# Expert tiles of 128 rows instead of 256, written out without a loop, in a decoder layer with eight experts

## The chip, the cores and the metric

The kernel runs on one core of a Trainium2 chip. The metric is the device time of one launch in microseconds. TensorE (PE) multiplies, VectorE (DVE) and ScalarE (ACT) work on tiles, GpSimd (POOL) does elementwise work and issues the indirect DMAs, SyncE (SP) issues the other DMAs. Each engine works through its own instruction stream; semaphores tie them.

## The reference

A decoder layer on x of 16 x 128 rows of 256 features, in float32:

```python
x = _layernorm(x + _L0_attn_ref(x, ...))           # linear attention, 16 heads
x = _layernorm(x + _L0_xattn_ref(x, ctx, ctx, ...))  # cross attention
x = _layernorm(x + _L0_ffn_ref(x, ...))            # 8 experts, 2 chosen for each row

def _L0_ffn_ref(x, wg1, bg1, wg2, w_in, w_out):    # E, H, K = 8, 512, 2
    g = gelu(xt @ wg1 + bg1, approximate=False)
    probs = softmax(g @ wg2)
    top_vals, top_idx = top_k(probs, K)
    gates = zeros_like(probs).at[arange(n)[:, None], top_idx].set(top_vals)
    h = gelu(einsum('nd,edh->enh', xt, w_in), approximate=False)
    o = einsum('enh,ehd->end', h, w_out)
    return einsum('ne,end->nd', gates, o)
```

The reference computes all experts for every row and multiplies most by zero. The kernel computes the two chosen ones: 2 x 2048 = 4096 pairs of a row and a choice.

## The kernel before, in words

**Attention stage** (to about 261 us of the span). The 16 batch entries of 128 rows go through a software pipeline; `pipeline` (L299) writes eight passes out and loops over the rest. Its third norm gives X2, one tile of 128 x 256 per entry, which SyncE stores to the DRAM table x2d twice, once for each choice (L366, L367). Meanwhile the experts' weights come in, and ScalarE and VectorE split each into two f16 parts, EW (L659, L671, L885, L970).

**Routing** (to about 295 us). VectorE makes the softmax, the two best experts and a slot for each pair. Pairs of one expert stand together, and each expert's pairs are padded to whole tiles of TW rows. MAXT is the greatest number of tiles there can be. Two small matrix products give a table `home` (for each slot the row of x2d that it takes, or a spare row of zeros) and `gate`; `texp` (L965) says for each tile which expert it belongs to.

**Expert stage**, 23 tiles of TW = 256 rows, in two halves of 128. Tile t passes through:
- `gather` (L502): POOL, two indirect DMAs, rows of x2d to TX, four tiles deep;
- `tile_turn` (L1321): PE transposes the four 128x128 pieces into a bank; ACT copies them as f16 (`tile_high`, L674), DVE subtracts to get the low part (`tile_low`, L973);
- `up` (L1336): 24 matmuls by `split3` (L288): high x high, high x low, low x high, for two chunks of features and four of hidden units. The weights stand in the array, the 256 rows stream: 128x256 f16;
- `hidden` (L680): ACT takes Gelu of two banks, 128x512 each; `split_hidden` (L980): DVE rounds to f16 (HH) and subtracts (HL), each twice;
- `down` (L1348): 24 matmuls, 12 for each half. The hidden parts stand in the array, 256 columns of the expert's w_out stream;
- `gated` (L689): ACT scales each half with its gate to Y; `put` (L512): POOL, two indirect DMAs, Y to the DRAM table `parts`.

The expert of a tile is a register: `expert_of` (L1333) loads it from texp. Weights of `up` and `down` are slices of EW at that register, so PE's sequencer computes addresses in the stream. PE's order is turn(t+2), up(t+1), down(t); the number for the tile after next is loaded behind the first quarter of `down` (L1361). The tiles are in rounds of TR = 4: one round written out, a loop `Fori` over four rounds with waits against registers, and three last tiles written out (L1372 to L1384).

**Last stage.** SyncE loads all of x2d's first half to rows_all beside the start of the expert stage (L377), and after the last put both halves of `parts` in four groups (L386). POOL adds the first part (L534), DVE the second (L1015), DVE takes the statistics (L1017 to L1022), POOL the power -1/2 (L538, L541), DVE the shift (L1009), ACT scales (L719), SyncE stores (L391). All are in groups of GT = 4 entries.

Of the kernel before, what the change touches and what calls it, by code (L numbers as in the profile page):

```python
# [36 lines left out]
P = 128  # L37
# [25 lines left out]
def decoder_layer(nc, x, ctx, wpack, rows, vecs, wg1, bg1, wg2, w_in, w_out, out):  # L63
# [3 lines left out]
    with es:  # L67
# [97 lines left out]
        spare_i = sb("spare_i", [P, MAXC], mybir.dt.int32)  # L165
        spare_f = sb("spare_f", [P, MAXC])
# [23 lines left out]
        table = sb("table", [P, MAXC])  # L190
        home = sb("home", [P, MAXC], mybir.dt.int32)
        gate = sb("gate", [P, MAXC])
        passed = sb("passed", [P, MAXI * TR, NE])
        texp_f = sb("texp_f", [P, MAXI * TR])
        texp = sb("texp", [P, MAXI * TR], mybir.dt.int32)
# [4 lines left out]

        TX = [sb(f"TX{k}", [P, HALVES, D]) for k in range(TR)]
        TXh = [t[:].bitcast(f16).rearrange("p (c t) -> p c t", c=KC) for t in (QS[0], QS[1])]
        TXl = [t[:].bitcast(f16).rearrange("p (c t) -> p c t", c=KC) for t in (XB[0], XB[1])]
        HF = [scratch[:, 1024 * k:1024 * k + 1024].rearrange("p (h t) -> p h t", h=HC) for k in range(2)]
        HH = [t[:].bitcast(f16).rearrange("p (h t) -> p h t", h=HC) for t in QV]
        HL = [t[:].rearrange("p k d -> p (k d)").bitcast(f16).rearrange("p (h t) -> p h t", h=HC) for t in R]
        Y = [t[:].rearrange("p c t -> p (c t)").rearrange("p (f d) -> p f d", f=HALVES) for t in QKT]

        HOT = [weights[:, 2048 * k:2048 * k + 2048].rearrange("p (b t) -> p b t", b=NB) for k in range(2)]
        COLS = rows_all[:].rearrange("p b d -> p (b d)")[:, 0:2 * NB * 2 * MAXC]\  # L210
            .rearrange("p (k b v c) -> p k b v c", k=2, b=NB, v=2)
        HOTC = scratch[:, 0:2 * NB * MAXC].rearrange("p (k b c) -> p k b c", k=2, b=NB)
        gate_v = gate[:].rearrange("q (i k f) -> q i k f", k=TR, f=HALVES)
        texp_v = texp[0:1, :].rearrange("q (i k) -> q i k", k=TR)
# [51 lines left out]
        s_x2ld = sem("s_x2ld")  # L266
        s_hot, s_cols, s_tab_ps, s_table = sem("s_hot"), sem("s_cols"), sem("s_tab_ps"), sem("s_table")
        s_tld = [[sem(f"s_tld{k}{f}") for f in range(HALVES)] for k in range(TR)]
# [6 lines left out]
        s_put = [[sem(f"s_put{k}{f}") for f in range(HALVES)] for k in range(2)]  # L275
        s_fst, s_fve, s_frs = sem("s_fst"), sem("s_fve"), sem("s_frs")
        s_fy, s_outs = sem("s_fy"), sem("s_outs")
        s_fs0, s_fnm = sem("s_fs0"), sem("s_fnm")
# [15 lines left out]

        def within(t):

            return not isinstance(t, int) or t < MAXT
# [26 lines left out]
        def _(sp):  # L324
# [48 lines left out]
            sp.wait_ge(s_tab_ps, 1)  # L373
            sp.wait_ge(s_x2st[0], 16 * NB)
            sp.wait_ge(s_x2st[1], 16 * NB)
            for g in range(NB // GT):
                sp.dma_start(rows_all[:, GT * g:GT * g + GT, :],  # L377
                             x2d[0:NB * S].rearrange("(b s) d -> s b d", s=S)[:, GT * g:GT * g + GT, :])\
                  .then_inc(s_x2ld, 16)

            for f in range(HALVES):
                sp.wait_ge(s_put[0][f], 16 * ((MAXT + 1) // 2))
                sp.wait_ge(s_put[1][f], 16 * (MAXT // 2))
            for g in range(NB // GT):
                for k in range(2):
                    sp.dma_start(PT[k][:, GT * g:GT * g + GT, :],  # L386
                                 parts[k * NB * S:(k + 1) * NB * S].rearrange("(b s) d -> s b d", s=S)
                                 [:, GT * g:GT * g + GT, :]).then_inc(s_yld[g], 16)
# [8 lines left out]
        def _(pool):  # L397
# [34 lines left out]
            pool.iota(spare_i[:], [[P, MAXC]], base=2 * NB * S, channel_multiplier=1).then_inc(s_cst, 1)  # L432
# [69 lines left out]
            def gather(t):  # L502

                if t >= TR:
                    pool.wait_ge(s_tT, t - TR + 1)
                for f in range(HALVES):
                    pool.nop(nofuse=True)
                    pool.indirect_dma_start(TX[t % TR][:, f, :], None, x2d,  # L508
                                            bass.IndirectOffsetOnAxis(ap=home[:, HALVES * t + f:HALVES * t + f + 1], axis=0))\
                        .then_inc(s_tld[t % TR][f], 16)  # L510

            def put(t):  # L512

                pool.wait_ge(s_y, 2 * t + 2)
                for f in range(HALVES):
                    pool.nop(nofuse=True)
                    pool.indirect_dma_start(parts, bass.IndirectOffsetOnAxis(ap=home[:, HALVES * t + f:HALVES * t + f + 1], axis=0),  # L517
                                            Y[t % 2][:, f, :], None).then_inc(s_put[t % 2][f], 16)
# [4 lines left out]
            for t in range(TR):  # L523
                gather(t)
            for t in range(MAXT):
                if t + TR < MAXT:
                    gather(t + TR)
                put(t)

            for g in range(NB // GT):  # L530
                rows4 = slice(GT * g, GT * g + GT)
                pool.wait_ge(s_x2ld, 16 * (NB // GT))
                pool.wait_ge(s_yld[g], 32)
                pool.tensor_tensor(rows_all[:, rows4, :], rows_all[:, rows4, :], PT[0][:, rows4, :], ALU.add)\  # L534
                    .then_inc(s_fs0, 1)
                if g >= 1:
                    pool.wait_ge(s_fve, g)
                    pool.tensor_tensor(frs[:, GT * g - GT:GT * g], fve[:, GT * g - GT:GT * g],  # L538
                                       neghalf[:, 0:GT], ALU.pow).then_inc(s_frs, 1)
            pool.wait_ge(s_fve, NB // GT)  # L540
            pool.tensor_tensor(frs[:, NB - GT:NB], fve[:, NB - GT:NB], neghalf[:, 0:GT], ALU.pow).then_inc(s_frs, 1)  # L541
# [3 lines left out]
        def _(act):  # L545
# [128 lines left out]
            def tile_high(t, k):  # L674
                act.wait_ge(s_tT, t + 1)
                if past(t, 2):
                    act.wait_ge(s_up, t - 1)
                copy(TXh[k % 2][:], bank[6 + k % 2][:, :].rearrange("p (c t) -> p c t", c=KC), s_tTh)

            def hidden(t, k):  # L680
                act.wait_ge(s_up, t + 1)
                if past(t, 2):
                    act.wait_ge(s_hl, 2 * (t - 1))
                for g in range(2):
                    act.activation(HF[k % 2][:, 2 * g:2 * g + 2, :],  # L685
                                   bank[2 * (k % 2) + g][:, :].rearrange("p (h t) -> p h t", h=2),
                                   ACT.Gelu, scale=1.0 / WSCALE).then_inc(s_hf, 1)

            def gated(i, k):  # L689
# [733 lines left out]
```

## Time and profile before

| | |
|---|---|
| median of 3 runs | 480.92 us (478.15 to 482.7) |
| profiled execution | 481.26 us |
| its span, first to last instruction | 479.5 us |
| mean granted clock of TensorE | 0.906 of 2.4 GHz |
| PE busy | 388.5 us (81%) |
| DVE, ACT, POOL busy | 302.9, 220.1, 257.7 us |
| chain that ended last | PE 74%, DVE 12%, DMA 4% |

The busy share is an average over stages: PE is busy nearly without a break in most of the attention stage and in the expert stage, and little in routing and at the end. An engine name with a q (PEldq) marks work of its sequencer, such as register arithmetic; it is not counted as busy. A matmul's record lasts longer than its place in the stream, so the distance between the starts of neighbours tells the pace, not their length. PEld is the load of the standing operand.

### The profile page before, as it was taken

What the parts mean: (1) busy time and instruction counts of PE and PEld (TensorE: products, weight loads), DVE (VectorE), ACT (ScalarE), POOL (GpSimd) and SP (SyncE); (2) the same over time, 40 slices, a digit from 0 to 9 for tenths busy, and PEclk for the clock granted to TensorE, in tenths of its full rate; (3) what the DMA queues carried; (4) which work ended last, traced back from release to release, by engine and by line L of the source; (5) the groups of instructions that cost most, each with busy time, mean ns of one, the idle gap of its engine ahead of it and who ended that gap; (6) DMA issues with size and microseconds to landing.
All of it is one profiled execution on the core that took longest, in us unless ns stands there. A gap on an engine that the chain in (4) does not pass through costs nothing.

```text
span 479.5 us, 13172 instructions
## 1 busy us (share of the span) xinstructions
PE 388.5 (81%) x4409; PEld 320.8 (67%) x4410; DVE 302.9 (63%) x731; ACT 220.1 (46%) x527; POOL 257.7 (54%) x312
## 2 busy tenths in 40 slices
PE   3688999999999999999976443499999999998000
PEld 1466888877878877787744443288989898996000
DVE  2557788888888888888540496355555555553092
ACT  2233666666666666666645100344444444443015
POOL 7244456655766575676442002727677777653392
PEclk9879999999999999999996558599999999999555
DMA  7202202333322434411215001902223223221653
GB/s 240 65 25 65 89 3 68 122 124 123 94 65 85 120 120 120 153 55 34 80 57 186 12 0 56 309 32 89 90 89 98 88 90 96 89 75 56 220 193 134
DMA packets 33045, 46.85 MB, mean 98 GB/s; under 512 B 3952, under 2 KB 27120, under 8 KB 33008
## 3 DMA queue, kind: packets, MB, share of 16 engines
q1 hardware_dynamic: 28592, 34.29, 22.4%
q0 software_dynamic: 4416, 12.06, 7.8%
q8 instruction: 23, 0.38, 0.3%
q14 instruction: 14, 0.11, 0.1%
HBM read 27.73 MB, written 18.61 MB: 97 GB/s over the span
## 4 chain that ended last, share of the span: by engine, by line
PE 74%; DVE 12%; DMA 4%; issue 3%; POOL 3%; ACT 2%; SPq 0%; ACTq 0%; POOLq 0%; DVEq 0%
PE bank L292 24%; PE bank L1358 12%; PE bank L1049 11%; PE bank L1054 4%; PE bank L1214 3%; PE bank L1263 3%; PE bank L1248 3%; PE bank L1267 3%; PE bank L1329 2%; PE bank L1163 2%; PE bank L1148 2%; DMA TX<-x2d,home 2%; PE bank L1069 1%; PE bank L1165 1%; DVE fst L1017 1%
## 5 line engine op out<-in xcount | busy, mean ns | idle before, releaser
L508 POOL DMA_INDIRECT TX<-x2d,home x46 | 50.3, 1093 | 51.3 <-issue 51.3
L517 POOL DMA_INDIRECT parts<-QKT,home x46 | 45.4, 988 | 40.6 <-ACT QKT L697 30.0
L292 PE MATMUL bank<-QS,EW 128*128 128x256 f16 x368 | 64.9, 275 | 0.1
L444 POOL TENSOR_TENSOR rstd<-veps,neghalf 128x1 f32<-128x1 f32 x48 | 37.3, 777 | 44.1 <-DVE veps L771 43.8
L1358 PE MATMUL bank<-EW,QV 128*128 x368 | 55.3, 273 | 0.5 <-DVE R L988 0.4
L292 PE MATMUL bank<-XB,EW 128*128 128x256 f16 x184 | 50.6, 275 | 0.0
L986 DVE CAST QV<-scratch 128x512 f16<-128x512 f32 x46 | 23.3, 507 | 38.0 <-ACT scratch L685 38.0
L867 DVE TENSOR_REDUCE NM<-bank 128x4 bf16<-128x512 f32 x64 | 39.7, 683 | 8.4 <-PE bank L1214 8.4
L685 ACT ACTIVATE scratch<-bank 128x512 f32<-128x512 f32 x46 | 25.0, 595 | 39.4 <-PE bank L292 39.4
L451 POOL TENSOR_SCALAR X<-R,mv,rstd 128x256 f32<-128x256 f32 x32 | 39.8, 1243 | 5.7 <-POOL rstd L444 5.7
L292 PEld LDWEIGHTS bank<-QS,EW 128*128 x368 | 36.3, 99 | 4.8 <-issue 0.5
L1358 PEld LDWEIGHTS bank<-EW,QV 128*128 128x128 f16 x368 | 35.7, 98 | 5.3 <-issue 1.2
L636 ACT ACTIVATE EW<-bank 128x512 f32<-128x512 f32 x64 | 33.0, 603 | 10.6 <-PE bank L1248 10.6
L697 ACT ACTIVATE QKT<-bank,gate 128x256 f32<-128x256 f32 x46 | 19.3, 470 | 37.8 <-PE bank L1358 37.8
L1358 PE MATMUL bank<-EW,R 128*128 x184 | 35.1, 273 | 0.0
L292 PE MATMUL bank<-weights,XCTh 128*128 128x512 f16 (+1 forms) x128 | 33.1, 349 | 1.6 <-DVE XCTl L777 1.6
L988 DVE TENSOR_TENSOR R<-scratch,QV 128x512 f16<-128x512 f32 x46 | 33.3, 724 | 1.6
L977 DVE TENSOR_TENSOR XB<-bank,QS 128x512 f16<-128x512 f32 x23 | 15.9, 691 | 22.3 <-ACT QS L563 22.3
L464 POOL TENSOR_TENSOR QE<-QE,qrec 128x256 f32<-128x256 f32 x16 | 9.9, 621 | 33.4 <-DVE qrec L815 33.4
L292 PE MATMUL bank<-XCTh,weights 128*128 128x128 f16 x256 | 27.5, 223 | 0.0
L1329 PE MATMUL bank<-ident,TX 128*128 128x128 f32 x92 | 14.9, 288 | 13.1 <-DVE EW L970 12.5
L292 PE MATMUL bank<-XCTl,weights 128*128 128x128 f16 x128 | 23.6, 222 | 0.0
(197 smaller groups left out, 968.5 us busy)
## 6 DMA issues: line engine op xcount, KB each, us to landing
x2d<-blank SPq DMA_DIRECT2D x16, 384.0 KB, 3.9
scratch<-w_in SPq DMA_DIRECT2D x8, 512.0 KB, 3.9
scratch<-w_out SPq DMA_DIRECT2D x8, 512.0 KB, 3.9
x2d<-X SPq DMA_DIRECT2D x32, 128.0 KB, 3.5
EW<-parts SPq DMA_DIRECT2D x8, 512.0 KB, 7.8
XC<-x SPq DMA_DIRECT2D x16, 128.0 KB, 3.2
XC<-ctx SPq DMA_DIRECT2D x16, 128.0 KB, 3.3
rows_all<-x2d SPq DMA_DIRECT2D x4, 512.0 KB, 8.8
```

The lines of the kernel that those rows point to most:

```text
L292: last = pe.matmul(dst, a(c), b(c), start=(c == 0 and i == 0), stop=(c == n - 1 and i == 2))
L444: pool.tensor_tensor(rstd[n][p][:], veps[n][p][:], neghalf[:, 0:1], ALU.pow).then_inc(s_rs[n], 1)
L451: pool.tensor_scalar(dst, src, mv[n][p][:, 0:1], rstd[n][p][:], ALU.subtract, ALU.mult).then_inc(signal, 1)
L508: pool.indirect_dma_start(TX[t % TR][:, f, :], None, x2d, bass.IndirectOffsetOnAxis(ap=home[:, HALVES * t + f:HALVES * t + f + 1], axis=0))\
L517: pool.indirect_dma_start(parts, bass.IndirectOffsetOnAxis(ap=home[:, HALVES * t + f:HALVES * t + f + 1], axis=0), Y[t % 2][:, f, :], None ...
L636: act.activation(EX[p][:, u, :, :], chunks(bank[SC_BANK[u]], 4), ACT.Exp, scale=DH ** -0.5)\
L685: act.activation(HF[k % 2][:, 2 * g:2 * g + 2, :], bank[2 * (k % 2) + g][:, :].rearrange("p (h t) -> p h t", h=2), ACT.Gelu, scale=1.0 / W ...
L867: dve.tensor_reduce(NM[p][:, u, 0:4], chunks(bank[NAT_BANK[u]], 4), AX.X, ALU.max, negate=True).then_inc(s_mx, 1)
L988: dve.tensor_tensor(HL[k % 2][:, part, :], HF[k % 2][:, part, :], HH[k % 2][:, part, :], ALU.subtract)\
L1049: last = pe.matmul(dst, a(c), b(c), start=(c == 0), stop=(c == KC - 1))
L1329: last = pe.transpose(bank[6 + k % 2][:, c * TW + f * P:c * TW + (f + 1) * P], TX[k][:, f, c * P:(c + 1) * P], ident[:])
L1358: last = pe.matmul(bank[4 + k % 2][:, f * D:(f + 1) * D], a[k % 2][:, h, f * P:(f + 1) * P], b[:, h, :], start=(h == 0 and i == 0 and f == 0),
```

## The change

- A tile has 128 rows (TW = P), so MAXT becomes 39. `up` is 24 matmuls of 128 columns, `down` 12 of 256, `tile_turn` two transposes.
- The rounds and the loop are gone: all engines have the 39 tiles written out, with waits against constants. TX has eight buffers of one tile, Y four.
- The third norm's X2 is halved: its variance and epsilon are multiplied by 4 ahead of the power. The gate's and the experts' Gelu take a scale of 2 to undo it. The step that applies the gate moves from ACT to DVE and adds the halved row from TX, so each of the two parts holds half of the row; `gather` therefore waits until this step of the tile eight before is done, and `put` stands ahead of it.
- The hidden values in f16 (HH) come from a second Gelu on ACT instead of a rounding on DVE.
- The load of rows_all and POOL's addition are gone. The last stage adds the two parts on DVE, in eight groups of two entries; the first parts are loaded by SyncE, the second by ACT's queue.
- The routing's tables have 39 columns instead of 48.

The diff, cut: removed lines that stand in the functions above are mostly left out, and so are the routing's changes of MAXC to MAXT and the declarations.

```diff
-GT = 4
-
-HALVES = 2
-TW = HALVES * P
+GT = 2
+TW = P
 MAXT = (2 * NB * S + NE * (TW - 1)) // TW
-TR = 4
-MAXI = -(-MAXT // TR)
-MAXC = MAXI * TR * HALVES
+NX, NY = 8, 4
...
+        TX = [sb(f"TX{k}", [P, D]) for k in range(NX)]
+        Y = [QKT[k // 2][:].rearrange("p c t -> p (c t)")[:, k % 2 * D:k % 2 * D + D] for k in range(NY)]
...
+                sp.dma_start(PT[0][:, GT * g:GT * g + GT, :],
+                             parts[0:NB * S].rearrange("(b s) d -> s b d", s=S)[:, GT * g:GT * g + GT, :])\
+                  .then_inc(s_yld[g], 16)
             for g in range(NB // GT):
...
+                if t >= NX:
+                    pool.wait_ge(s_y, t - NX + 1)
+                pool.nop(nofuse=True)
+                pool.indirect_dma_start(TX[t % NX][:], None, x2d, bass.IndirectOffsetOnAxis(ap=home[:, t:t + 1], axis=0))\
+                    .then_inc(s_tld[t % NX], 16)
             def put(t):
...
+                pool.wait_ge(s_y, t + 1)
+                pool.nop(nofuse=True)
+                pool.indirect_dma_start(parts, bass.IndirectOffsetOnAxis(ap=home[:, t:t + 1], axis=0), Y[t % NY], None)\
+                    .then_inc(s_put[t % NY], 16)
...
             for t in range(MAXT):
-                if t + TR < MAXT:
-                    gather(t + TR)
                 put(t)
+                if t + NX < MAXT:
+                    gather(t + NX)
...
             for g in range(NB // GT):
...
+                rows = slice(GT * g, GT * g + GT)
+                pool.wait_ge(s_fve, g + 1)
+                pool.tensor_tensor(frs[:, rows], fve[:, rows], neghalf[:, 0:GT], ALU.pow).then_inc(s_frs, 1)
...
-                               bias=bg1_c[:]).then_inc(s_gg, 1)
+                               bias=bg1_c[:], scale=2.0).then_inc(s_gg, 1)
...
+            def hidden(t):
                 act.wait_ge(s_up, t + 1)
...
+                if t >= 2:
+                    act.wait_ge(s_hl, t - 1)
+                    act.wait_ge(s_dn, t - 1)
+                for dst, signal in ((HF, s_hf), (HH, s_hh)):
+                    act.activation(dst[t % 2], chunks(bank[t % 2], HC), ACT.Gelu, scale=2.0 / WSCALE).then_inc(signal, 1)
...
+            tile_high(0)
+            tile_high(1)
+            hidden(0)
+            for t in range(MAXT):
+                if t + 2 < MAXT:
+                    tile_high(t + 2)
+                if t + 1 < MAXT:
+                    hidden(t + 1)
+            for r in range(NY):
+                act.wait_ge(s_put[r], 16 * len(range(r, MAXT, NY)))
+            for g in range(NB // GT):
+                act.dma_start(PT[1][:, GT * g:GT * g + GT, :],
+                              parts[NB * S:2 * NB * S].rearrange("(b s) d -> s b d", s=S)[:, GT * g:GT * g + GT, :])\
+                   .then_inc(s_yld[g], 16)
             for b in range(NB):
...
-                dve.tensor_scalar(veps[n][p][:], mv[n][p][:, 1:2], EPS, None, ALU.add).then_inc(s_ve[n], 1)
+                grow = (1.0, 1.0, 4.0)[n]
+                dve.tensor_scalar(veps[n][p][:], mv[n][p][:, 1:2], grow, grow * EPS, ALU.mult, ALU.add).then_inc(s_ve[n], 1)
...
                 dve.scalar_tensor_tensor(EW_v[:, e, 1, p, :], EWF[p], WSCALE, EW_v[:, e, 0, p, :],
                                          ALU.mult, ALU.subtract).then_inc(s_ewl, 1)
...
+            def tile_low(t):
                 dve.wait_ge(s_tTh, t + 1)
...
+                if t >= 2:
                     dve.wait_ge(s_up, t - 1)
...
+                dve.tensor_tensor(TXl[t % 2], chunks(bank[6 + t % 2], KC), TXh[t % 2], ALU.subtract).then_inc(s_tTl, 1)
+            def hidden_low(t):
+                dve.wait_ge(s_hf, t + 1)
+                dve.wait_ge(s_hh, t + 1)
+                if t >= 2:
+                    dve.wait_ge(s_dn, t - 1)
+                dve.tensor_tensor(HL[t % 2], HF[t % 2], HH[t % 2], ALU.subtract).then_inc(s_hl, 1)
+            def gated(t):
+                dve.wait_ge(s_dn, t + 1)
+                if t >= NY:
+                    dve.wait_ge(s_put[t % NY], 16 * (t // NY))
+                dve.scalar_tensor_tensor(Y[t % NY], bank[4 + t % 2][:, 0:D], gate[:, t:t + 1], TX[t % NX][:],
+                                         ALU.mult, ALU.add).then_inc(s_y, 1)
+            tile_low(0)
+            tile_low(1)
+            hidden_low(0)
+            for t in range(MAXT):
+                if t + 2 < MAXT:
+                    tile_low(t + 2)
+                if t + 1 < MAXT:
+                    hidden_low(t + 1)
...
+                gated(t)
             def shift_rows(g):
...
+                rows = slice(GT * g, GT * g + GT)
                 dve.wait_ge(s_frs, g + 1)
...
+                dve.scalar_tensor_tensor(fnm[:, rows], fmv[:, rows, 0], -1.0, frs[:, rows], ALU.mult, ALU.mult)\
                    .then_inc(s_fnm, 1)
             for g in range(NB // GT):
...
+                rows = slice(GT * g, GT * g + GT)
+                dve.wait_ge(s_yld[g], 32)
+                small(dve.tensor_tensor(rows_all[:, rows, :], PT[0][:, rows, :], PT[1][:, rows, :], ALU.add))
                 for b in range(GT * g, GT * g + GT):
...
             last.then_inc(s_tab_ps, 1)
...
+            def tile_turn(t):
+                pe.wait_ge(s_tld[t % NX], 16 * (t // NX) + 16)
+                if t >= 2:
                     pe.wait_ge(s_tTl, t - 1)
...
+                turn(bank[6 + t % 2], lambda c: TX[t % NX][:, c * P:(c + 1) * P], KC).then_inc(s_tT, 1)
+            def expert_of(t):
+                return pe.value_load(texp_v[:, t:t + 1], min_val=0, max_val=NE - 1)
+            def up(t, e):
                 pe.wait_ge(s_tTl, t + 1)
...
+                if t >= 2:
+                    pe.wait_ge(s_hf, t - 1)
+                    pe.wait_ge(s_hh, t - 1)
                 wi_h, wi_l = (EW_v[:, e, lo, 0, :].rearrange("p (k h) -> p k h", k=KC) for lo in range(2))
                 for h in range(HC):
...
+                    last = split3(pe, bank[t % 2][:, h * P:(h + 1) * P],
                                   lambda c: wi_h[:, c, h * P:(h + 1) * P], lambda c: wi_l[:, c, h * P:(h + 1) * P],
...
+                                  lambda c: TXh[t % 2][:, c, :], lambda c: TXl[t % 2][:, c, :])
                 last.then_inc(s_up, 1)
...
+            def down(t, e):
                 loaded = None
...
+                pe.wait_ge(s_hl, t + 1)
+                if t >= 2:
+                    pe.wait_ge(s_y, t - 1)
                 wo_h, wo_l = (EW_v[:, e, lo, 1, :].rearrange("p (k d) -> p k d", k=HC) for lo in range(2))
                 for h in range(HC):
                     for i, (a, b) in enumerate(((HH, wo_h), (HH, wo_l), (HL, wo_h))):
...
+                        last = pe.matmul(bank[4 + t % 2][:, 0:D], a[t % 2][:, h, :], b[:, h, :],
+                                         start=(h == 0 and i == 0), stop=(h == HC - 1 and i == 2))
+                    if h == 0 and t + 2 < MAXT:
+                        loaded = expert_of(t + 2)
                 last.then_inc(s_dn, 1)
                 return loaded
             pe.wait_ge(s_texp, 1)
             pe.wait_ge(s_ewl, 2 * NE)
             pe.wait_ge(s_table, 2)
...
+            tile_turn(0)
+            tile_turn(1)
+            e, e_next = expert_of(0), expert_of(1)
+            up(0, e)
+            for t in range(MAXT):
+                if t + 2 < MAXT:
+                    tile_turn(t + 2)
+                if t + 1 < MAXT:
+                    up(t + 1, e_next)
+                e, e_next = e_next, down(t, e)
```

## Rows read from the trace of the kernel before

**Rows 1.** The chain of waits in order of time, expert stage: start us, us, what, how many.

```profile
309.05 3.66 PE bank L292 x24
...
347.69 2.62 PE bank L292 x24
...
353.37 2.62 PE bank L292 x24
...
438.88 2.81 PE bank L1358 x24
```

**Rows 2.** Window, its us; busy PE, PEld, DVE, ACT, POOL; clock; DMA share, GB/s.

```profile
335.30:358.60 23.30, 23.30 (x213) 20.68 (x211) 12.74 (x22) 9.64 (x20) 16.52 (x17) 1.00 0.29 92
```

**Rows 3.** Instructions of lines, sequencer: ns min/median/max, first and last start us.

```profile
L292 PEldq FUSED_REGOPS  x16: 46/46/51, 427.3 to 429.1; - x16
...
L1358 PEldq FUSED_REGOPS  x8: 46/46/60, 429.4 to 431.1; - x8
...
L1334 PEldq TENSOR_LOAD <-texp x1: 302/302/302, 429.7 to 429.7; - x1
...
L292 PEldq FUSED_REGOPS  x1: 46/46/46, 431.3 to 431.3; - x1
...
L1358 PEldq FUSED_REGOPS  x8: 46/46/60, 315.6 to 317.2; - x8
...
L292 PEldq FUSED_REGOPS  x10: 46/46/46, 317.6 to 318.7; - x10
```

**Rows 4.** Timeline of PE, attention stage, 12 matmuls between these starts.

```profile
171.94 0.22 PE L292 MATMUL bank<-XCTh,weights 128*128 128x128 f16 x1
...
172.61 1.11 PE L1049 MATMUL bank<-X1T,weights 128*128 128x128 f32 x8
```

**Rows 5.** Groups by line: busy us, mean ns of one, idle before.

```profile
L508 POOL DMA_INDIRECT TX<-x2d,home x46 | 50.3, 1093 | 51.3 <-issue 51.3
...
L685 ACT ACTIVATE scratch<-bank 128x512 f32<-128x512 f32 x46 | 25.0, 595 | 39.4 <-PE bank L292 39.4
...
L988 DVE TENSOR_TENSOR R<-scratch,QV 128x512 f16<-128x512 f32 x46 | 33.3, 724 | 1.6
...
L1017 DVE BATCH_NORM_STATS2 fst<-rows_all 128x6 f32<-128x256 f32 x16 | 5.6, 414 | 0.1
```

**Rows 6.** Timeline, before the expert stage: start us, us, idle before.

```profile
296.93 0.33 SPq L348 DMA_DIRECT2D scratch<-w_in  x1
298.06 0.33 SPq L348 DMA_DIRECT2D scratch<-w_out  x1
298.50 2.87 SPq L377 DMA_DIRECT2D rows_all<-x2d  x4
...
300.50 1.06 ACT L671 ACTIVATE EW<-scratch 128x1024 f16<-128x1024 f32 x1 [29.27 <-DMA scratch<-w_in]
...
303.98 1.06 ACT L671 ACTIVATE EW<-scratch 128x1024 f16<-128x1024 f32 x1 [2.43 <-DMA scratch<-w_out]
...
306.40 1.09 PE L1329 MATMUL bank<-ident,TX 128*128 128x128 f32 x4 [12.49 <-DVE EW L970]
```

**Rows 7.** Timeline, last stage.

```profile
444.57 0.97 POOL L517 DMA_INDIRECT parts<-QKT,home  x1 [0.30 <-issue]
447.15 7.41 SPq L386 DMA_DIRECT2D EW<-parts  x8
452.62 2.34 POOL L534 TENSOR_TENSOR rows_all<-rows_all,EW 128x1024 f32<-128x1024 f32 x1 [7.08 <-DMA EW<-parts]
...
458.55 2.07 POOL L538 TENSOR_TENSOR frs<-fve,neghalf 128x4 f32<-128x4 f32 x1
...
470.65 1.01 POOL L541 TENSOR_TENSOR frs<-fve,neghalf 128x4 f32<-128x4 f32 x1 [1.13 <-DVE fve L1022]
```

**Rows 8.** Busy time in two stretches with gaps on PE.

```profile
246.00:252.80 6.80, 4.02 (x59) 2.88 (x60) 1.88 (x5) 2.12 (x6) 3.10 (x5) 1.00 0.42 142
288.00:295.00 7.00, 4.42 (x36) 3.98 (x35) 4.83 (x17) 0.00 (x0) 0.00 (x0) 1.00 0.00 0
```

More of the change, by code:

```diff
@@ L164, in decoder_layer @@
         along = sb("along", [P, P])
[L165 to L166 removed]
+        spare_i = sb("spare_i", [P, MAXT], mybir.dt.int32)
+        spare_f = sb("spare_f", [P, MAXT])
         down8 = sb("down8", [P, NE])
@@ L189, in decoder_layer @@
         shift = sb("shift", [P, 2, NB])
[L190 to L195, printed above, removed]
+        table = sb("table", [P, MAXT])
+        home = sb("home", [P, MAXT], mybir.dt.int32)
+        gate = sb("gate", [P, MAXT])
+        passed = sb("passed", [P, MAXT, NE])
+        texp_f = sb("texp_f", [P, MAXT])
+        texp = sb("texp", [P, MAXT], mybir.dt.int32)
         EW_v = EW[:].rearrange("q e l (p n) -> q e l p n", p=2)
@@ L370, in _ @@
                 expert_part(piece // 2, piece % 2, piece)
-            sp.wait_ge(s_tab_ps, 1)
-            sp.wait_ge(s_x2st[0], 16 * NB)
-            sp.wait_ge(s_x2st[1], 16 * NB)
+            for r in range(NY):
+                sp.wait_ge(s_put[r], 16 * len(range(r, MAXT, NY)))
             for g in range(NB // GT):
[L377 to L388, printed above, removed]
+                sp.dma_start(PT[0][:, GT * g:GT * g + GT, :],
+                             parts[0:NB * S].rearrange("(b s) d -> s b d", s=S)[:, GT * g:GT * g + GT, :])\
+                  .then_inc(s_yld[g], 16)
             for g in range(NB // GT):
@@ L699, in _ @@
-            act.wait_ge(s_table, 2)
-            tile_high(0, 0)
-            tile_high(1, 1)
-            hidden(0, 0)
-            def tiles(i, n=TR):
-                for k in range(n):
-                    if within(TR * i + k + 2):
-                        tile_high(TR * i + k + 2, k + 2)
-                    if within(TR * i + k + 1):
-                        hidden(TR * i + k + 1, k + 1)
-                    gated(i, k)
-            tiles(0)
-            with act.Fori(1, MAXI - 1) as i:
-                tiles(i)
@@ L716, in _ @@
+            for r in range(NY):
+                act.wait_ge(s_put[r], 16 * len(range(r, MAXT, NY)))
[3 more added lines that the diff above has]
+                   .then_inc(s_yld[g], 16)
             for b in range(NB):
@@ L1021, in _ @@
                 dve.wait_ge(s_fst, 2 * GT * (g + 1))
-                dve.tensor_scalar(fve[:, rows4], fmv[:, rows4, 1], EPS, None, ALU.add).then_inc(s_fve, 1)
+                dve.tensor_scalar(fve[:, rows], fmv[:, rows, 1], EPS, None, ALU.add).then_inc(s_fve, 1)
                 if g >= 1:
@@ L1315, in _ @@
                     pe.wait_ge(s_cols, 4 * (b // 4) + 2 * k + 2)
-                    last = pe.matmul(bank[6][:, 0:2 * MAXC], HOT[k][:, b, :],
+                    last = pe.matmul(bank[6][:, 0:2 * MAXT], HOT[k][:, b, :],
                                      COLS[:, k, b, :, :].rearrange("p v c -> p (v c)"),
@@ L1356, in down @@
                     for i, (a, b) in enumerate(((HH, wo_h), (HH, wo_l), (HL, wo_h))):
-                        for f in range(HALVES):
-                            last = pe.matmul(bank[4 + k % 2][:, f * D:(f + 1) * D], a[k % 2][:, h, f * P:(f + 1) * P],
-                                             b[:, h, :], start=(h == 0 and i == 0 and f == 0),
-                                             stop=(h == HC - 1 and i == 2 and f == HALVES - 1))
-                    if h == 0 and following is not None:
-                        loaded = expert_of(*following)
+                        last = pe.matmul(bank[4 + t % 2][:, 0:D], a[t % 2][:, h, :], b[:, h, :],
+                                         start=(h == 0 and i == 0), stop=(h == HC - 1 and i == 2))
+                    if h == 0 and t + 2 < MAXT:
+                        loaded = expert_of(t + 2)
                 last.then_inc(s_dn, 1)
```

162 lines of the change are left out of this document (24 added, 138 removed).

## The prediction, made before the changed kernel was run

> **What bounds the kernel now.** I read the chain of waits first. From 309.05 to 441.69 us it is TensorE alone, 23 expert tiles one after the other; two neighbouring tiles start 5.68 us apart [rows 1]. The reader is to see how regular this is: 24 matmuls up, 24 down, each 2.62 us, so one matmul per 0.109 us, and four transposes. TensorE is busy for all of 23.3 us at granted clock 1.00 (2.4 GHz) [rows 2]. So the stage is bound by columns: 256 moving columns per matmul. That reading promises much for this change, since 39 tiles of 128 rows are 4992 rows and 23 of 256 are 5888. But the time between matmuls depends on two things, the array and the sequencer that feeds it, and the second is seen only in one view: the instructions of a line, where rows with a q are the sequencer's own. Each expert weight is addressed by a register, and the program computes these addresses between matmuls.
>
> **The sequencer's price.** Where nothing holds it, the 16 register steps of one tile's up matmuls start from 427.3 to 429.1 us, the 8 of its down matmuls from 429.4 to 431.1 with a load of the next expert number in the middle (0.30 us itself), and the next tile's first one starts at 431.3 [rows 3]. That is 4.0 us for a tile. A second place has an empty queue behind a wait: down from 315.6, next up from 317.6, 1.9 to 2.0 us with both waits of that stretch; with 2.1 for the up part (427.3 to 429.4) it is 4.05 [rows 3]. One step costs 1.8/15 = 0.12 us, whether one, two or four matmuls stand between it and the next. Today this is hidden: 4.05 against 5.68 of array time. It is a price per tile, not per row.
>
> **The change, part by part.**
>
> *Array time of a tile.* Up: 24 matmuls of 128 columns. The same form with fixed addresses ran 12 in 172.61 - 171.94 = 0.67 us, 0.056 each [rows 4]; 24 x 0.056 = 1.34. Down: 12 of 256 columns, 12 x 0.109 = 1.31. Two transposes, 0.22 (the four of a tile fill the 5.68 less 5.24). Together 2.87 us, 39 x 2.87 = 112, against 132.6 now. If the array alone decided, the stage would lose 20 us.
>
> *Sequencer time of a tile.* The code addresses the same 16 + 8 weight pieces per tile and loads one expert number; halving the rows removes none of these. Writing the tiles out removes the loop's own register arithmetic, but both stretches of rows 3 lie in tiles that are already written out, so it is not in the 4.05. The cost is therefore 4.05 us per tile. Lower end 3.95 (a short pause seen in the up part gone), upper end 4.15. It is larger than 2.87, so TensorE waits for its own sequencer 1.2 us in every tile. This is what is late next.
>
> *The other engines in 4.05 us.* ScalarE: one copy and two passes of 128x512 at 0.60, 1.6 us. VectorE: a low part, a subtraction of 0.72 and the gate step that moves there from ScalarE, each of these two at most 0.72: under 2.2 us [rows 5]. The rounding to f16 leaves VectorE, a second Gelu on ScalarE takes its place; from the last up matmul to ready hidden parts it is about 0.3 + 1.1 + 0.8 = 2.2 us, and a down comes a whole period after its up. POOL: one gather and one put, 2 x (1.09 + 0.30) = 2.8 us at most [rows 5]. put now stands ahead of the next gather and waits for the gate step, with seven tiles gathered ahead: nothing. Four result buffers instead of two cover a put's 2.6 us. All are hidden; with the cover of 4.05 gone, POOL at 2.8 would be nearly level with the array's 2.87.
>
> *Start of the stage.* The loads of rows_all are taken out of SyncE. They were issued at 298.50, right behind the last expert weights (298.06), which were used from 303.98, 5.9 us later; the weights issued at 296.93 without that company were used from 300.50, 3.6 us later [rows 6]. I take 3.6 for both: 2.3 us earlier. Now up(0) waits for one small turned tile in place of two large ones (2.65 us from 306.40 to 309.05), about 0.8 less. Ends: 0 and 4 us. I take up(0) at 305.9. The table of 39 columns instead of 48 is worth a little on VectorE, inside these ends.
>
> *The stage as a whole.* up(0) at half clock about 2.7 us, then 2.2 for the hidden parts: down(0) starts near 310.9. Then 37 x 4.05 = 149.9: 460.8. Two tiles without a number to load, but the last down waits for its hidden parts: down(37) 1.3, a wait of 0.5, down(38) 1.3 and the drain 0.3, so 464.5. Before it was 441.7 [rows 1]. **+22.8 us.**
>
> *The end.* Before, from 441.7: the two last puts (second at 444.57), loads issued at 447.15, first sum at 452.62, end of the span at 479.5: 37.8 us [rows 1, 7]. After: gate step 0.5, POOL 0.8, one put 2.6: loads issued after 3.9 instead of 5.5. Half the size per load and two queues: I take 4.0 instead of 5.5 to the first group (ends 3 and 6). POOL's sum is gone; that sum of 2.34 and the power of 2.07 made 4.5 us a group four times. Now eight groups: VectorE adds at most 0.72, two statistics of 0.41 [rows 5], some small steps, 2.0; POOL's power is 2.07 beside VectorE's work and 1.01 alone [rows 7]. They alternate: about 2.1 each. 3.9 + 4.0 + 1.9 + 7 x 2.1 = 24.5; last power, shift and scaling 2.3; output 4.5 (4.8 before, a smaller piece): 31.3. **-6.5 us**, ends -3 and -10.
>
> *Free.* A row leaves stage two halved: the factor goes into a tensor_scalar and into activation scales that are there anyway, and into the gate step's second operand. Attention does not change.
>
> **Sum.** 481.26 us (profiled execution; span 479.5) + 22.8 - 6.5 = 497.5. That execution is 0.1% from the median of 480.92, so the difference is not carried further.
>
> **Rivals.**
>
> *Faster: the address steps do not hold the array.* If they ran beside the matmuls with so few columns, the array's 2.87 would bind: 37 x 1.18 = 43.7 us less, about 454 us. For it: no record before shows TensorE idle inside an up stretch. Against it: the steps keep 0.12 us of distance even with an empty queue [rows 3]. It decides from a tile of 3.65 us down; there the 16 us are gone.
> The page Advanced Engine Details and Errata of the Trainium skill (Sequencer Loop) says that further engine instructions can be read and queued while control work runs, which would favour this rival.
> A second page bears on its size: TensorE: Matmul & The Clock Gate of the Trainium skill (Back-to-back issue gap) gives about 81 ns for a sustained pair at 128 columns. The neighbours in [rows 4] stand 56 ns apart, so the trace disagrees; by the page's figure this rival would give an array tile of about 3.5 us and, an estimate, some 476 us, still under the sequencer's 4.05, so my sum would not move.
>
> *Much slower: the clock.* TensorE is now busy 2.87 of 4.05 us, 71%. At half clock (1.2 GHz) the array needs twice 2.65 for the matmuls, near 5.6 us with the transposes, and would bind: all the time at half clock gives +57, half the time about 525 us. Against it: between 246 and 252.8 us it was busy 4.02 of 6.80 and between 288 and 295 us 4.42 of 7.00, both at granted 1.00 [rows 8]. For it: both stretches were followed by a drop, behind a longer pause. The pause here is one of under 1 us per tile.
> The same clock page (A second HAM failure mode) describes such a swing from micro-idles between groups of matmuls; that is this rival.
>
> *About the same: a part of the steps is saved.* 3.6 to 3.7 us a tile, for instance if a step costs less with only one matmul behind it: 478 to 485 us.
>
> **Chances.** Forecast 0.71 (its own range 490 to 505: 4 us from the tile's bounds, 3 from start and end each); clock 0.13; faster 0.09; same 0.07. The range 486 to 514 leaves out most of the faster and the clock case and a little of the others, some 0.2. 1% is about what a measurement of this kernel can tell from no change: faster 0.09, same 0.06, slower 0.85.
>
> **What would show it.** Right: up stretches of 24 matmuls that take near 2.0 us with 0.08 between neighbours instead of 0.056, a gap at each expert number's load, tiles 4.05 apart, TensorE's idle put down to issue, not to VectorE or ScalarE; the expert stage ending near 464; eight groups 2.1 apart at the end. Wrong: tiles 2.9 apart at full clock, register steps closer than 0.12, fewer than 24 of them per tile, or granted clock 0.5 inside the stage.

## The result, and the profile after

The kernel after takes **502.82 us** (median of 10 runs, 500.38 to 504.71) where the kernel before takes 481.22 (10 runs, 478.15 to 483.64). The ratio is 1.044, 95% interval 1.0404 to 1.0476: slower by 4.4%. The profiled execution took 502.64 us, its span is 500.1. The forecast was 497.5, in a range of 486 to 514: 16 us more than before, where the profiled executions show 21.4 more.

The chain of waits of the kernel after in the expert stage (start us, us, what, how many) answers to [rows 1]:

```profile
308.78 2.74 PE bank L288 x24
...
340.76 1.78 PE bank L288 x24
342.54 0.00 issue
342.55 0.51 PE bank L1308 x3
343.06 0.41 issue
343.47 1.17 PE bank L1308 x9
344.63 0.22 PE bank L1010 x2
344.85 1.78 PE bank L288 x24
...
365.64 1.73 PE bank L288 x24
```

Six tiles lie between 340.76 and 365.64: 4.15 us each (4.14 over the 30 tiles up to 464.84). A tile of 128 rows costs 73% of the 5.68 us of one of 256 rows, and there are 39 instead of 23. The 24 matmuls of L288 take 1.78 us here, 0.074 each, and three matmuls into each down there is a pause of 0.4 us that the view calls issue: TensorE waited for nothing that another engine does. It stands where the program loads the next expert number. The list of waits of the whole stage (engine, line, waited for: us in total, times, longest) puts 14.6 us of TensorE's idle before these matmuls down to issue and 0.5 us to VectorE:

```profile
PE bank L1308 <- issue: 14.6, 38, 0.5
...
PE bank L1308 <- DVE R L943: 0.5, 1, 0.5
```

The instructions of the two lines in one tile show the sequencer's steps (ns min/median/max, first and last start), and answer to [rows 3]:

```profile
L288 PEldq FUSED_REGOPS  x16: 46/46/46, 361.0 to 363.0; - x16
...
L1308 PEldq FUSED_REGOPS  x8: 46/46/46, 363.2 to 364.8; - x8
```

The same 16 and 8 as before, in 3.8 us; the first step of the next tile starts at 365.1, 4.1 us behind this tile's. The pause is only a third of what the tile is longer than the array's 2.87 us: 0.4 us are the pause, 0.4 the up part (1.78 instead of 1.34), 0.4 the 12 matmuls of down (1.68 instead of 1.31). The last two show in the distance between neighbours and not as idle time. And the busy time of a stretch of the stage (columns as in [rows 2]) shows that the clock stayed at 1.00 with TensorE idle 10% of the time:

```profile
320.00:345.00 25.00, 22.47 (x232) 17.30 (x229) 9.64 (x19) 8.85 (x19) 11.78 (x12) 1.00 0.22 66
```

In the last stage, timeline of ScalarE's queue and GpSimd (answers to [rows 7]):

```profile
474.06 4.28 ACTq L671 DMA_DIRECT2D EW<-parts  x8
...
481.53 1.14 POOL L512 TENSOR_TENSOR frs<-fve,neghalf 128x2 f32<-128x2 f32 x1 [0.70 <-DVE fve L978]
483.39 1.13 POOL L512 TENSOR_TENSOR frs<-fve,neghalf 128x2 f32<-128x2 f32 x1 [0.73 <-DVE fve L978]
```

The last matmul ends at 470.23 (468.72 + 1.51 in the chain), so from there to the end of the span it is 29.9 us, against 37.8 before. The groups are 1.87 us apart.

### The profile page after: what moved, and what is told of

The parts are those of the page before. It is cut to its first block, busy times and chain, and to the rows that moved or that the text cites. A ratio compares the mean times of both kernels' runs of the same rounds, so it can differ in the third digit from the quotient of the medians.

```text
span 500.1 us, 14096 instructions
## 1 busy us (share of the span) xinstructions
PE 402.3 (80%) x4695; PEld 318.7 (64%) x4695; DVE 292.8 (59%) x745; ACT 222.3 (44%) x529; POOL 231.1 (46%) x298
## 4 chain that ended last, share of the span: by engine, by line
PE 76%; DVE 11%; issue 6%; DMA 3%; ACT 2%; POOL 1%; ACTq 0%; SPq 0%; DVEq 0%; POOLq 0%
PE bank L288 25%; PE bank L1308 13%; PE bank L1005 10%; PE bank L1010 6%; PE bank L1170 3%; PE bank L1219 3%; PE bank L1204 3%; PE bank L1272 3%; PE bank L1223 3%; PE bank L1104 2%; PE bank L1119 2%; PE bank L1025 1%; PE bank L1121 1%; DVE fst L973 1%; DMA scratch<-w_out 1%
## 5 line engine op out<-in xcount | busy, mean ns | idle before, releaser
L496 POOL DMA_INDIRECT parts<-QKT,home x39 | 38.5, 986 | 88.2 <-DVE QKT L949 88.2
L288 PE MATMUL bank<-QS,EW 128*128 128x128 f16 x624 | 77.7, 228 | 0.8 <-DVE XB L936 0.7
L943 DVE TENSOR_TENSOR R<-scratch,QV 128x512 f16<-128x512 f32 x39 | 27.0, 692 | 84.7 <-ACT QV L657 84.7
L1308 PE MATMUL bank<-EW,QV 128*128 x312 | 57.7, 276 | 15.8 <-issue 14.6
L288 PE MATMUL bank<-XB,EW 128*128 128x128 f16 x312 | 65.4, 222 | 0.0
L288 PEld LDWEIGHTS bank<-QS,EW 128*128 x624 | 58.3, 98 | 11.2 <-issue 1.8
L489 POOL DMA_INDIRECT TX<-x2d,home x39 | 38.1, 976 | 50.8 <-issue 50.8
L1308 PE MATMUL bank<-EW,R 128*128 x156 | 42.5, 273 | 0.0
L534 ACT ACTIVATE QS<-bank 128x256 f16<-128x256 f32 x39 | 15.0, 385 | 46.7 <-PE bank L1010 46.7
L288 PE MATMUL bank<-weights,XCTh 128*128 128x512 f16 (+1 forms) x128 | 32.0, 340 | 1.7 <-DVE XCTl L736 1.7
L288 PEld LDWEIGHTS bank<-XB,EW 128*128 x312 | 31.2, 100 | 0.5
L288 PE MATMUL bank<-XCTh,weights 128*128 128x128 f16 x256 | 27.1, 221 | 0.0
L949 DVE SCALAR_TENSOR_TENSOR QKT<-bank,gate,TX 128x256 f32<-128x256 f32 x39 | 18.9, 484 | 10.3 <-PE bank L1308 10.1
L288 PE MATMUL bank<-XCTl,weights 128*128 128x128 f16 x128 | 23.3, 220 | 0.0
```

The costliest lines, as they stand in the source:

```text
L288: last = pe.matmul(dst, a(c), b(c), start=(c == 0 and i == 0), stop=(c == n - 1 and i == 2))
L489: pool.indirect_dma_start(TX[t % NX][:], None, x2d, bass.IndirectOffsetOnAxis(ap=home[:, t:t + 1], axis=0))\
L943: dve.tensor_tensor(HL[t % 2], HF[t % 2], HH[t % 2], ALU.subtract).then_inc(s_hl, 1)
L1308: last = pe.matmul(bank[4 + t % 2][:, 0:D], a[t % 2][:, h, :], b[:, h, :], start=(h == 0 and i == 0), stop=(h == HC - 1 and i == 2))
```

## The experiments

Theory: what TensorE's sequencer does between matmuls (24 address steps and one load of an expert number per tile) sets the tile. Rivals: the shape of 128 columns is what costs; a chain through ScalarE and VectorE or GpSimd's queue sets it; the written-out code costs by itself. Every ratio is to runs of the kernel before taken beside it. Experiments 8 and 9 ran on another chip than 1 to 7, so they are compared with the others by ratio.

**1. Constant experts in the kernel after.**

```diff
-                return pe.value_load(texp_v[:, t:t + 1], min_val=0, max_val=NE - 1)
+                return t * NE // MAXT
```

> The kernel after, with the expert of every tile a constant of the program instead of a number loaded from the table: no number is loaded and no weight address is worked out between matmuls; the matmuls, their shapes and all waits are the same. It leaves out the routed choice of the weights (tile t takes the weights of expert t*16/39). Theory (the sequencer's address steps set the tile): the tile falls from 4.14 us to what the array needs, 2.9 to 3.1, with 128-column matmuls 0.056 apart instead of 0.083; 37 x 1.1 = 41 us less, about 460 (454 to 465), and the expert stage ends near 431. Rival (the shape sets it: 128-column pairs, or a wait on VectorE or ScalarE between tiles): the tile stays near 4.1 and the time near 503. Between them: if GpSimd's gather and put (2.0 us each tile) or the chain up, hidden parts, down is next, a tile of 3.3 to 3.6 and 470 to 480.

(There are 8 experts, so by the edit tile t takes the weights of expert 8t/39, not 16t/39.)

Measured: **456.34 us** (453.8 to 457.62), ratio 0.9453 (0.9419 to 0.9486). The chain of waits now has no issue in it:

```profile
340.27 1.34 PE bank L288 x24
341.61 1.31 PE bank L1308 x12
342.92 0.22 PE bank L1010 x2
343.14 1.34 PE bank L288 x24
```

343.14 - 340.27 = 2.87 us a tile, and 502.82 - 456.34 = 46.5 us is 37 x 1.26. The same matmuls with the same waits lose 30% of the tile when the number's load and the address work go. The shape and the other engines are out as causes: they are all still there. The code is still written out too, though shorter by the address steps; experiment 6 tests that rival by itself. 24 x 0.056 is the 1.34 of the up part.

**2. Constant experts in the kernel before** (`return k % NE` in the place of the load).

> The kernel before, with the same edit: the expert of every tile is a constant (k modulo 16), no number loaded, no address worked out inside a round of the loop. It leaves out the routed choice of the weights. Theory (with 256 rows the 4.05 us of sequencer work lie under 5.68 us of array work): no change, 479 to 481; the few tenths at the loop's edges at most. Rival (the address steps cost array time with 256 rows too): each of 48 distances of a tile shrinks, 1 us a tile or more, 455 or less.

Measured: 479.04 us (477.55 to 479.99), ratio 0.9942 (0.9918 to 0.9966): 0.6% less. The chain:

```profile
345.67 2.62 PE bank L292 x24
348.29 2.62 PE bank L1358 x24
350.91 0.44 PE bank L1329 x4
351.35 2.62 PE bank L292 x24
```

The tile is 5.68 us with and without address work. So the same steps that cost 47 us in the one kernel lie under the array in the other. The 3 us that are gone are more than the few tenths expected. In the two traces the last down starts 2.9 us earlier, and 1.6 of these stand already at up(0), ahead of every expert address; for the remaining 1.3 us no run shows the cause.

**3. The expert number loaded twice.**

```diff
-                    if h == 0 and t + 2 < MAXT:
+                    if h % 2 == 0 and t + 2 < MAXT:
```

> The kernel after, with the next expert number loaded twice in a tile (behind the matmuls of h=0 and again behind those of h=2; the second value is used). Nothing else changes and the result is the same. Theory (everything that the sequencer does between matmuls adds to the tile): one load is 0.30 us itself and about 0.3 more until the next address step, so 37 x 0.5 to 0.65 = 18 to 24 us more: 521 to 527. Rival (the sequencer runs ahead and has slack under the array or under a wait): no change, 503.

Measured: **529.19 us** (526.33 to 530.24), ratio 1.0962 (1.0924 to 1.1001): 26.4 us more than the kernel after, or 0.69 a tile. The chain has a second pause, behind nine down matmuls:

```profile
347.90 1.99 PE bank L288 x24
349.88 0.00 issue
349.89 0.51 PE bank L1308 x3
350.40 0.41 issue
350.81 0.84 PE bank L1308 x6
351.65 0.31 issue
351.96 0.55 PE bank L1308 x3
352.51 0.22 PE bank L1010 x2
352.73 1.88 PE bank L288 x24
```

4.83 us from one up to the next, against 4.14. The sequencer has no slack at this place. A load costs 0.69, a little over the bound of 0.65 that was set. Of this 0.30 is the load as the profile shows it; the 0.39 that are left are a remainder.

**4. Eight address steps fewer, all matmuls kept.** The low part of w_in is read at the address of its high part.

```diff
-    lambda c: wi_l[:, c, h * P:(h + 1) * P],
+    lambda c: wi_h[:, c, h * P:(h + 1) * P],
```

> The kernel after, with the low part of w_in read from the address of its high part: 8 of the 24 weight addresses of a tile are the same as another and are not worked out again; the matmuls, their number and shapes stay. It leaves out the low part of w_in. The constant expert took 46 us off, so the number of steps should be what counts. Theory (every address step is 0.12 us of the tile): 8 x 0.12 x 38 = 36 us less, 465 (460 to 470), tile near 3.15. Rival (only the load of the expert number and what hangs on it costs, the steps hide under the matmuls): no change, 500 to 503. Between: if the array's 2.9 us and some waits at the seams bind first, 470 to 475.

Measured: **464.60 us** (462.59 to 466.63), ratio 0.9654 (0.9595 to 0.9714). 38.2 us less: 1.03 per tile over 37 tiles, 0.13 for each of the eight steps, or more, since the array begins to bind. The tile is 3.10 us ((361.86 - 340.15)/7):

```profile
340.15 1.34 PE bank L288 x24
341.49 1.46 PE bank L1308 x12
342.95 0.22 PE bank L1010 x2
343.17 1.34 PE bank L288 x24
...
361.86 1.34 PE bank L288 x24
```

With eight steps left the up part is already at the array's 1.34. Experiment 4 prices a step (0.13, near the pitch of 0.12 in [rows 3]), experiment 3 a load (0.69), and experiment 1 shows what is left when both go. 24 steps and a load make 3.6 to 3.8 us by these prices; the other 0.3 to 0.5 us of the 4.14 are priced by no run.

**5. The height alone put back.** 23 tiles of 256 rows, written out; halved rows and last stage in eight groups as in the kernel after.

```diff
-TW = P
+TW = 2 * P
-NX, NY = 8, 4
+NX, NY = 4, 2
```

> The kernel after, with the tile's height alone put back: 23 tiles of 256 rows, written out without a loop, with the rows halved in stage two and the last stage in eight groups kept. Theory (the tile's height costs +26 us, the rest of the change gains): the tile is back at 5.68 us (23 x 5.68 = 131 us for the stage), the tail stays 7 to 8 us shorter than before, the loop's edges are worth about 1 us: 470 to 475, below both kernels. Rival (writing the tiles out costs by itself, by code that has to be fetched): the stage is longer than 132 us by 5 us or more and the time 478 or over.

Measured: **514.45 us** (512.36 to 519.97), ratio 1.0662 (1.0612 to 1.0711). It is slower than either kernel. The theory fails; the rival's sign is met (478 or over), but the chain shows another reason than the written-out code:

```profile
340.61 0.99 POOL parts L501
341.90 2.75 DMA TX<-x2d,home
344.65 1.82 issue
346.47 0.63 PE bank L1297 x4
347.10 4.30 PE bank L289 x24
```

TensorE stands for 3.0 us before its turn (L1297), for a gather that was queued late, in every second tile. In the kernel after, the gate step adds TX itself, so a tile's buffer comes free only behind that step, and a put stands ahead of the next gather on GpSimd. With four buffers a gather is issued two puts after the gate step: 2.6 us of puts, 2.6 of gathers, 2.8 to land, 8 us, where one tile of 5.7 is the time there is. The 24 matmuls behind this pause take 4.30 instead of 2.62 us: the clock fell with it. Behind six of the ten pauses in the trace they take 3.78 to 4.30, behind the four others 2.63. The window of that stretch shows a granted clock of 0.91:

```profile
340.00:360.00 20.00, 16.64 (x136) 13.82 (x133) 6.72 (x13) 7.39 (x14) 11.18 (x12) 0.91 0.21 68
```

So this run tells of the number of buffers, and nothing yet of the height.

**6. The same with six tile buffers** (`NX, NY = 6, 2`).

> The kernel of tiles of 256 rows written out (the run before it of this kind took 514 us), with six tile buffers instead of four. There a gather could be issued only behind the gate step and both puts of the tile four earlier: 2.6 us of puts, 2.6 of gathers and 2.8 to land are 8 us against one tile of 5.7 until the turn that needs it, and TensorE's idle of 3 us stood at that turn. Theory (that queue order on GpSimd with too few buffers was the whole loss): with two more the gather has 11 us more, TensorE runs without a gap, tile 5.68, 470 to 475, below both kernels. Rival (written out code of 256 rows costs by itself, by fetching): idle of TensorE elsewhere than at the turns, 485 or more.

Measured: **476.46 us** (474.34 to 479.59), ratio 0.9882 (0.9824 to 0.994). The order of the queue with too few buffers was the whole loss, and the written-out code of 256 rows costs nothing that shows in the tile. The chain is unbroken again:

```profile
346.08 2.62 PE bank L289 x24
348.70 2.62 PE bank L1327 x24
...
351.76 2.62 PE bank L289 x24
```

Against 502.82 this gives the height alone (with the buffers that go with it) **+26.4 us**, and the rest of the change a gain of 1.2% on the kernel before (0.6 to 1.8). It was 1.5 us over the expected range; the next experiments tell of the start.

**7. The four loads of rows_all put back** on SyncE, behind the last w_out.

> The kernel after, with the four loads of rows_all put back on SyncE behind the expert weights' loads; nobody uses what they bring, and the last stage waits for them long after they are in. Nothing else changes. Theory of the prediction (they held back the last expert weights by 2.3 us): 505, and from the last w_out's issue to its use 2.3 us more than the 5.6 of the kernel after. Rival (what delays w_out is its own transfers and the gathers, which run in both kernels): no change, 502 to 503.

Measured: 503.32 us (501.95 to 504.89), ratio 1.0462 (1.0418 to 1.0506): no difference to the kernel after that can be told. From the issue of the last w_out to its use, in the chain of this kernel:

```profile
298.07 6.50 DMA scratch<-w_out
```

and of the kernel after:

```profile
299.03 5.57 DMA scratch<-w_out
```

So the loads cost 0.9 us in this pair of traces, not the 2.3 of the forecast. Over all traces the stretch is 5.9, 6.2 and 6.5 us in the three with the loads (before, experiments 2 and 7) and 4.9 to 5.7 in the eight without. The queues' traffic of the kernel after from 295 to 308 us shows what else shares the engines with the last w_out: the last w_in, issued 1.2 us ahead of it (both are in q1), and eight gathers (q0) that move as much as these two:

```profile
q1 hardware_dynamic: 288, 1.05, 27.1%
q0 software_dynamic: 384, 1.05, 24.5%
```

**8. The table with 48 columns again.** The routing table has 39 columns in the kernel after and 48 before, so its 64 matmuls move 78 columns instead of 96.

```diff
-                    last = pe.matmul(bank[6][:, 0:2 * MAXT], HOT[k][:, b, :],
+                    last = pe.matmul(bank[6][:, 0:2 * MAXC], HOT[k][:, b, :],
```

and the buffers with it, so VectorE's work on the table is wider too.

> The kernel after, with its routing table of 39 columns (78 moving columns in each of the 64 table matmuls) widened to 48 (96 columns), as in the kernel before; the nine extra columns are used by nobody. In the trace of before 32 of these matmuls take 5.7 us and the last 14, at granted clock 1.00, 1.8 us; in the trace of after 62 take 13.5 us, 0.21 each, at granted clock 0.50 throughout, although they have fewer columns. Theory (the width of 78 columns is what makes them slow and holds the clock back): with 96 the 62 take 11 us as before, the expert stage starts 2 us or more earlier and the time is 500 to 501. Rival (the width has nothing to do with it; VectorE's faster feeding, or what stands ahead of this stretch, decides the clock): 0.21 each again, 502.5 to 503.5.

Measured: 501.33 us (499.41 to 502.24), ratio 1.043 (1.0385 to 1.0475). TensorE's timeline there, first in the kernel after, then with 48 columns:

```profile
281.10 13.49 PE L1272 MATMUL bank<-rows_all,weights 128*128 128x78 f32 x62 [0.73 <-DVE rows_all L910]
```

```profile
280.83 5.97 PE L1272 MATMUL bank<-rows_all,weights 128*128 128x96 f32 x32 [0.82 <-DVE rows_all L910]
286.95 2.00 PE L1272 MATMUL bank<-rows_all,weights 128*128 128x96 f32 x16 [0.15 <-DVE rows_all L910]
290.01 1.77 PE L1272 MATMUL bank<-rows_all,weights 128*128 128x96 f32 x14 [1.07 <-DVE rows_all L910]
```

More columns, less time: 62 matmuls in 10.9 us instead of 13.5. The windows from 287 to 293 us (its us, busy PE, granted clock, DMA share, GB/s) show the clock, again after first:

```profile
287.00:293.00 6.00, 6.00 (x30) 0.50 0.00 0
```

```profile
287.00:293.00 6.00, 3.72 (x30) 0.94 0.00 0
```

At 0.50 both need about the same 0.21 us per matmul (from 281 to 285 us it is 19 of them after, 20 with 48 columns); with 48 columns the clock then rises to 2.4 GHz, with 39 it stays at 1.2. VectorE's wider work is not what differs there: once the long row has begun, TensorE waits for VectorE in neither kernel until the clock has risen. All eleven traces divide in this way, the four with 96 moving columns and the seven with 78 or 92, so it isn't the luck of one execution. up(0) starts at 305.85 instead of 308.78; 0.4 us of this stand already ahead of the table's first matmul. The time is 1.5 us less, but by ratio, which takes the other chip into account, only 0.1%, some 0.5 us, and the two intervals overlap: the trace shows the gain, the timing can't confirm it.

**9. 256 rows, six buffers, and a table of 48 columns.**

> The kernel of 23 tiles of 256 rows, written out, with six tile buffers and the last stage in eight groups, and its table widened from 46 columns (92 moving) to 48 (96 moving), as in the kernel before. Theory (the width of the table's matmuls cost the start of the stage 2.4 us: up(0) at 311.4 against 309.0 before): up(0) near 309, 474 us, 1.5% below the kernel before. Rival (the width does nothing): 476.5 again.

Measured: **473.92 us** (471.62 to 476.55), ratio 0.9868 (0.9819 to 0.9917), the lowest time of this study: 1.3% below the kernel before and, by the two ratios, 5.5% below the kernel after. up(0) starts at 305.68 in the chain, earlier than the 309 expected and 5.7 us earlier than in experiment 6. Of these 3.4 us lie ahead of the table's first matmul, where the two kernels do the same. Its lead over experiment 6 is 0.14% by ratio, within the intervals.

## Why the prediction was right

**What bounds a tile: right.** It took the array's time (2.87) and the sequencer's (4.05) apart, and let the larger one decide. Experiment 1 measures the first as 2.87; the kernel after shows the second as 4.14, at the upper end of 3.95 to 4.15. The 0.09 too little are 37 x 0.09 = 3.3 us; the 4.05 were joined from an up part and a stretch of another tile in [rows 3], and whether that is the reason no run shows. Most signs named beforehand were there: idle of issue, 24 steps per tile, a pause at each number's load. Others came near: tiles 4.14 apart rather than 4.05, an up stretch of 1.8 us rather than 2.0, groups 1.87 apart rather than 2.1. The end of the expert stage, put near 464, came at 470.2.

**The start: wrong, +2.9 us.** up(0) was put at 305.9 and came at 308.78. The times in order, before and after: table ready 293.95 and 294.63; from there to the last w_out's issue 4.1 and 4.4; from issue to use 5.9 and 5.6; from use to up(0) 5.1 and 4.2. The turn's 0.8 was right (0.9). Failed: "2.3 us earlier" for the loads of rows_all, of which experiment 7 leaves 0.9. The last w_out takes 5.6 us without them too, so the comparison of two transfers in [rows 6] credited the loads with what has another cause; the w_in just ahead and the gathers run beside it in both kernels, and no run separates them. Failed too: "the table of 39 columns is worth a little"; it cost. VectorE was done with the table's columns 2.5 us earlier (289.5 against 292.0), but the table was ready 0.7 us later, and experiment 8 shows it ready 2.8 us earlier with 48 columns. The term had the wrong sign, and its size is larger than these 0.7 us. TensorE's router matmuls, ahead of all of this, start at different times in the two profiled executions, first before, then after:

```profile
261.35 7.00 PE L1069 MATMUL bank<-wg_f,scratch 64*128 64x8 f32 x32
```

```profile
259.74 6.99 PE L1025 MATMUL bank<-wg_f,scratch 64*128 64x8 f32 x32
```

In the eleven traces they start anywhere from 258.4 to 262.2, and experiment 2, with the kernel before's own code up to there, has 259.46. So these 1.6 us of the start are luck. From the table's first matmul to the table ready it takes 12.5 us before, 15.0 after and 12.5 with 48 columns: the narrow table cost 2.4 us. Without the luck the start would have missed by 4.5 us.

**The stage as a whole: 2.9 us long.** From down(0) (313.78) to the last matmul's end it is 156.4 us, against 153.6 forecast (464.5 - 310.9): nearly the tile's 0.09. The 5.0 us from up(0) to down(0) came out to a tenth, but not as they were added up: the forecast has TensorE wait 2.2 us for the hidden parts, while the chain fills this time with two transposes and up(1) (0.43 and 1.84).

**The end: right, 1.4 us shorter than forecast.** 29.9 instead of 31.3. Loads 3.8 us behind the last matmul (3.9), first group 3.7 later (4.0), groups 1.87 apart (2.1): GpSimd's power takes 1.13 for two entries and waits 0.7 for VectorE, so they alternate as forecast, a little faster.

**Sum.** 497.5 + 2.9 + 2.9 - 1.4 = 501.9; the remaining 0.7 lies outside the span, where the profiled execution of after has 2.5 us and that of before 1.8. Two errors of 2.9 us and the luck of 1.6 lie inside this sum. (A slip without consequence: by its own sum the loss vanishes at a tile of 3.61 us, 4.05 - 16.3/37, not 3.65.)

**The rivals.** Faster: shown false by the kernel after itself, and its size, "about 454", by experiment 1 at 456.34. It would have been the time if the address work ran beside the matmuls. The Trainium skill, Advanced Engine Details and Errata (Sequencer Loop), says that engine instructions can be read and queued while control work runs; this case agrees only with 256 rows, where the tile is 5.68 us with and without address work (experiment 2); with 128 rows the steps set the pace, 4.14 us against 2.87. By TensorE: Matmul & The Clock Gate of the Trainium skill (Back-to-back issue gap), 128 columns would take about 81 ns each; experiment 1 has 56 ns (1.34 us / 24), each with its own weight load, in every tile of the stage, so the measurement disagrees. Clock: did not come in the expert stage, where a tile's pause is about 0.4 us; experiment 5, with pauses of 3 us, shows that it was a real one, up to 4.30 us instead of 2.62 for the matmuls behind six of ten pauses. It did come elsewhere, in the table's matmuls, where the prediction did not look for it. Same: a step did not get cheaper with fewer columns behind it (0.13 in experiment 4).

## What to carry to other kernels

Cost a tile twice: once for the array, by columns, and once for the sequencer that feeds it, by address steps and loads, which don't shrink with the tile. A smaller tile pays only while the array's part is the larger. Before a tile is cut finer, look in the instructions of its lines for steps of the queue, and count the distinct dynamic addresses; a step fewer was worth 0.13 us here. And when a buffer's last reader moves later, count again how many buffers the gather behind it needs: two more were worth 38 us. A routing table narrowed by nine columns looked free and cost 2.4 us in the trace. And when two traces are compared, take the distances inside a stage: the router's matmuls moved by 1.9 us between two traces (before and experiment 2) whose code up to there is the same.

## What the runs showed of the hardware

- A dynamic weight address costs the sequencer 0.12 to 0.13 us (pitch in [rows 3], experiment 4); the step itself is shown as 0.046. A load of an expert number into a register is shown as 0.30 ([rows 3]) and costs 0.69 (experiment 3).
- 128-column f16 matmuls with fixed addresses run 0.056 us apart, 24 in a row in each tile of the stage (experiment 1).
- The granted clock stayed at 1.00 with TensorE busy 22.5 of 25 us in pieces with pauses of 0.4 us, and fell behind six of ten pauses of about 3 us (experiment 5).
- In the table's stretch the clock rose to 1.00 in the kernel before and in experiments 2, 8 and 9, and stayed at 0.50 in the kernel after and in experiments 1 and 3 to 7. At 0.50 the matmul takes 0.21 us in either width, so the narrower ones saved nothing and the clock did not rise. Why it did not, these runs do not show.
